# Last stage of an audio tower: where integers are made, how wide GELU reads, what GpSimd prepares, and how the stores are cut

### What is the reference?

```python
def _quant_per_tensor(x):
    scale = jnp.maximum(jnp.max(jnp.abs(x)), MIN_RANGE) / QP
    return (_ste_round(x / scale), scale)

def _qlinear(x2d, w, b):
    xq, sx = _quant_per_tensor(x2d)
    wq, sw = _quant_per_tensor(w)
    out = jnp.matmul(xq, wq.T) + b[None, :]
    return out * (sw * sx)
B, N, D = x.shape
h = _qlinear(x.reshape(-1, D), w1, b1)
h = jax.nn.gelu(h, approximate=False)
o = _qlinear(h, w2, b2)
return o.reshape(B, N, -1)
...
h = h + _L1_ffn_ref(_layernorm(h, axis=-1), L1_ffn_w1, L1_ffn_b1, L1_ffn_w2, L1_ffn_b2)
```

### Which lines change?

In the copy of the turned rows the shift back to integers is now done, so VectorE's separate pass (`integers`) is gone. GELU and the products before it work on groups of one, two, two and one chunks. GpSimd normalises and shifts the last two chunks and makes the bias rows. The second product goes tile by tile after the first chunk. VectorE shifts one half of the first chunk of `hid`. The stores take 4 tiles, the last four in twos, and each is cut into rows 0 to 111 and 112 to 124.

```diff
--- before.py
+++ after.py
...
         W1, W2, U, HID = range(4)
+        EVEN = TT // 16 * 16
+        STORES = [(t, t + 4) for t in range(0, NTILES - CT, 4)] + [(NTILES - 4, NTILES - 2), (NTILES - 2, NTILES)]
         UPB, HALF_K = 6, FC // 2
...
+        GROUPS_UP = ((0, 1), (1, 3), (3, 5), (5, 6))
+        UP = [(g, k) for g in range(len(GROUPS_UP)) for k in range(FC)]
+        TURN_AFTER = ((0, 0), (0, 4), (1, 0), (1, 4), (2, 1))
+        UP_BANK, bank = [], 0
+        for g, k in UP:
+            UP_BANK.append(bank)
+            bank += GROUPS_UP[g][1] - GROUPS_UP[g][0]
...
+        def wide(n):
+            g, _ = UP[n]
+            return GROUPS_UP[g][1] - GROUPS_UP[g][0]
+
+        def bank_taken_from(n):
+
+            last = UP_BANK[n] + wide(n) - 1 - UPB
+            return max([j for j in range(n) if UP_BANK[j] <= last], default=None)
         s = {n: m.sem(f"e_{n}") for n in names}
 
         block = stack.enter_context(nc.Block(no_gpsimd_drain=True))
@@ -2418,15 +2436,45 @@
             sp.dma_start(b2[:], io["L1_ffn_b2"].rearrange("(a d) -> a d", a=1).to_broadcast([BR, D])).then_inc(s["loaded"], 16)
...
             rows = out.rearrange("b (i p) d -> p (b i) d", p=TT)
-            for c in range(NCH):
-                sp.wait_ge(s["added"], CT * (c + 1))
-                sp.dma_start(rows[:, c * CT:(c + 1) * CT], h[:, c * CT:(c + 1) * CT]).then_inc(s["stored"], 16)
-            sp.wait_ge(s["stored"], 16 * NCH)
+            for first, last in STORES:
+                sp.wait_ge(s["added"], last)
+                for p0, p1 in ((0, EVEN), (EVEN, TT)):
+                    sp.dma_start(rows[p0:p1, first:last], h[p0:p1, first:last]).then_inc(s["stored"], 16)
+            sp.wait_ge(s["stored"], 16 * 2 * len(STORES))
 
         @block.gpsimd
         def _(pool):
...
             pool.memset(peak_p[:], 0.0).then_inc(s["zeroed"], 1)
             pool.memset(ones[:], 1.0).then_inc(s["zeroed"], 1)
+            for c in range(4, NCH):
+                for i in range(c * CT, (c + 1) * CT):
+                    pool.tensor_scalar(u[:, i], h[:, i, :], mv[:, i, 0:1], rstd[:, i:i + 1], ALU.subtract, ALU.mult)\
+                        .then_inc(s["normed_pool"], 1)
+                if c == 4:
+                    pool.wait_ge(s["scaled"], 1)
+                pool.wait_ge(s["normed_pool"], CT * (c - 3))
+                rows = u[:, c * CT:(c + 1) * CT, :]
+                pool.tensor_scalar(rows, rows, inv[:TT, U:U + 1], ROUND, ALU.mult, ALU.add).then_inc(s["u_shift_pool"], 1)
+            pool.wait_ge(s["loaded"], 48)
+            link(pool.tensor_scalar(b2_hi[:, 0], b2[:], 1.0, None, ALU.mult))
+            link(pool.tensor_tensor(b2_rest[:, 0], b2[:], b2_hi[:, 0], ALU.subtract))
+            link(pool.tensor_scalar(b2_hi[:, 1], b2_rest[:, 0], 1.0, None, ALU.mult))
+            link(pool.tensor_tensor(b2_rest[:, 1], b2_rest[:, 0], b2_hi[:, 1], ALU.subtract))
+            for k, part in enumerate((b2, b2_rest[:, 0], b2_rest[:, 1])):
+                src = part[:] if k == 0 else part
+                dst = b2_rest[:, 2] if k == 0 else part
+                link(pool.tensor_scalar(dst, src, pick[:, k:k + 1], None, ALU.mult))
+            link(pool.tensor_tensor(b2_rest[:, 0], b2_rest[:, 0], b2_rest[:, 2], ALU.add))
+            pool.tensor_tensor(b2_rows[:], b2_rest[:, 1], b2_rest[:, 0], ALU.add).then_inc(s["rows_ok"], 1)
+
         @block.scalar
         def _(act):
             def shift_u(c):
@@ -2436,26 +2484,30 @@
 
...
             act.wait_ge(s["scaled"], 1)
-            for c in range(4):
-                shift_u(c)
+            shift_u(0)
+            shift_u(1)
             act.wait_ge(s["biased"], 1)
-            for c in range(NCH):
-                for k in range(FC):
-                    act.wait_ge(s["up_mm"], c * FC + k + 1)
-                    act.activation(hid[:, k, c * CN:(c + 1) * CN], ps[:, (c * FC + k) % UPB, 0:CN], ACT.Gelu,
-                                   scale=out_scale[:, 0:1], bias=b1s[:, k:k + 1]).then_inc(s["gelu"], 1)
-                if c + 4 < NCH:
-                    shift_u(c + 4)
+            for n, (g, k) in enumerate(UP):
+                c0, c1 = GROUPS_UP[g]
+                b0 = UP_BANK[n] % UPB
+                act.wait_ge(s["up_mm"], n + 1)
+                act.activation(hid[:, k, c0 * CN:c1 * CN].rearrange("p (c n) -> p c n", n=CN), ps[:, b0:b0 + c1 - c0, 0:CN],
+                               ACT.Gelu, scale=out_scale[:, 0:1], bias=b1s[:, k:k + 1]).then_inc(s["gelu"], 1)
+                if n in (1, 5):
+                    shift_u(2 + n // 5)
             act.wait_ge(s["scaled"], 2)
             for c in range(NCH):
-                for half in range(2):
+                for half in range(2 if c else 1):
                     rows = hid[:, half * HALF_K:(half + 1) * HALF_K, c * CN:(c + 1) * CN]
                     act.activation(rows, rows, ACT.Copy, scale=inv[:, HID:HID + 1], bias=ROUND).then_inc(s["q_shift"], 1)
 
         @block.tensor
         def _(pe):
             def turn(c):
-                pe.wait_ge(s["u_int"], c + 1)
+                if c < 4:
+                    pe.wait_ge(s["u_shift"], c + 1)
+                else:
+                    pe.wait_ge(s["u_shift_pool"], c - 3)
...
             peak(U, peak_p)
             turn(0)
-            for c in range(NCH):
-                pe.wait_ge(s["u_ready"], c + 1)
-                for k in range(FC):
-                    n = c * FC + k
-                    if n >= UPB:
-                        pe.wait_ge(s["gelu"], n - UPB + 1)
-                    for kc in range(KC):
-                        mm = pe.matmul(ps[:, n % UPB, 0:CN], w1T[:, kc, k * P:(k + 1) * P], uT[:, kc, c * CN:(c + 1) * CN],
-                                       start=kc == 0, stop=kc == KC - 1)
-                    mm.then_inc(s["up_mm"], 1)
-                    if k == HALF_K - 1 and c + 1 < NCH:
-                        turn(c + 1)
+            for n, (g, k) in enumerate(UP):
+                c0, c1 = GROUPS_UP[g]
+                if k == 0:
+                    pe.wait_ge(s["u_ready"], c1)
+                before = bank_taken_from(n)
+                if before is not None:
+                    pe.wait_ge(s["gelu"], before + 1)
+                for kc in range(KC):
+                    for c in range(c0, c1):
+                        mm = pe.matmul(ps[:, UP_BANK[n] % UPB + c - c0, 0:CN], w1T[:, kc, k * P:(k + 1) * P],
+                                       uT[:, kc, c * CN:(c + 1) * CN], start=kc == 0, stop=kc == KC - 1)
+                mm.then_inc(s["up_mm"], 1)
+                if (g, k) in TURN_AFTER:
+                    turn(1 + TURN_AFTER.index((g, k)))
             peak(HID, peak_hid)
-            pe.wait_ge(s["gelu"], NCH * FC)
+            pe.wait_ge(s["gelu"], len(UP))
             pe.wait_ge(s["scaled"], 2)
             pe.wait_ge(s["rows_ok"], 1)
             pe.wait_ge(s["zeroed"], 2)
-            for c in range(NCH):
-                for half in range(2):
-                    pe.wait_ge(s["q_ready"], 2 * c + half + 1)
-                    for i in range(CT):
-                        if c >= 2 and half == 0:
-                            pe.wait_ge(s["added"], (c - 2) * CT + i + 1)
-                        acc = ps[:TT, CT * (c % 2) + i, 0:D]
-                        if half == 0:
-                            pe.matmul(acc, ones[:], b2_rows[:], start=True, stop=False)
-                        for k in range(half * HALF_K, (half + 1) * HALF_K):
-                            mm = pe.matmul(acc, qh[:, c % 2, k, i * TT:(i + 1) * TT], w2T[:, k, :], start=False,
-                                           stop=k == FC - 1)
-                        if half == 1:
-                            mm.then_inc(s["down_mm"], 1)
+            def tile(c, i, half):
+                acc = ps[:TT, CT * (c % 2) + i, 0:D]
+                if half == 0:
+                    if c >= 2:
+                        pe.wait_ge(s["added"], (c - 2) * CT + i + 1)
+                    pe.matmul(acc, ones[:], b2_rows[:], start=True, stop=False)
+                for k in range(half * HALF_K, (half + 1) * HALF_K):
+                    mm = pe.matmul(acc, qh[:, c % 2, k, i * TT:(i + 1) * TT], w2T[:, k, :], start=False, stop=k == FC - 1)
+                if half == 1:
+                    mm.then_inc(s["down_mm"], 1)
+
+            for half in range(2):
+                pe.wait_ge(s["q_ready"], half + 1)
+                for i in range(CT):
+                    tile(0, i, half)
+            for c in range(1, NCH):
+                pe.wait_ge(s["q_ready"], 2 * c + 2)
+                for i in range(CT):
+                    tile(c, i, 0)
+                    tile(c, i, 1)
 
         @block.vector
         def _(dve):
@@ -2534,61 +2594,63 @@
                     dve.tensor_scalar(u[:, i], h[:, i, :], mv[:, i, 0:1], rstd[:, i:i + 1], ALU.subtract, ALU.mult)\
                        .then_inc(s["normed"], 1)
 
-            def integers(c):
```

(117 more changed lines are left out.)

### What does the profiler show before the change?

The page is one execution under the profiler, slowest core; times in us unless marked ns, Lnnn a source line. Parts: engine busy times, 40 slices in busy tenths (PEclk is TensorE's granted clock), DMA queues, the critical chain, the costliest instruction groups (busy, mean ns, idle before and its releaser), DMA issues. The chain is left out here.

```text
span 1660.0 us, 27954 instructions
## 1 busy us (share of the span) xinstructions
PE 1407.9 (85%) x10126; PEld 1078.8 (65%) x10126; DVE 1093.1 (66%) x2433; ACT 705.6 (43%) x1437; POOL 321.2 (19%) x243
## 2 busy tenths in 40 slices
PE   4578777989889889898698999998688999899676
PEld 3467776565665665654587888877665666666436
DVE  5676664767777667682564443577586687858596
ACT  1223131345455455355353554444324444334385
POOL 1111111233043034110100000756112230300000
PEclk8779897899999999999798999999889999999887
DMA  4000015224145135131711332424246352520002
GB/s 142 1 1 1 1 55 152 57 103 132 30 138 135 30 122 148 57 103 62 211 34 65 103 103 74 128 75 141 69 106 198 88 168 58 166 60 2 4 1 74
DMA packets 102584, 141.04 MB, mean 85 GB/s; under 512 B 30467, under 2 KB 91372, under 8 KB 102444
## 3 DMA queue, kind: packets, MB, share of 16 engines
q1 hardware_dynamic: 85644, 120.67, 24.6%
q0 software_dynamic: 12672, 13.45, 3.0%
q10 hardware_dynamic: 4134, 5.13, 1.1%
HBM read 77.27 MB, written 61.27 MB: 83 GB/s over the span
## 5 line engine op out<-in xcount | busy, mean ns | idle before, releaser
L1298 ACT ACTIVATE b_probs<-b_ps 125x500 f32<-125x500 f32 (+1 forms) x352 | 189.5, 569 | 132.0 <-PE b_ps L1159 119.3
L1562 DVE TENSOR_REDUCE b_neg<-b_ps 125x1 f32<-125x500 f32 (+3 forms) x304 | 180.9, 641 | 44.4 <-PE b_ps L1123 36.5
L1298 ACT ACTIVATE d_probs<-d_ps 125x504 f32<-125x504 f32 (+1 forms) x176 | 100.5, 589 | 150.4 <-PE d_ps L1159 137.6
L1118 PE MATMUL b_ps<-b_k_st,b_q_st 96*125 96x500 bf16 (+3 forms) x512 | 145.1, 346 | 21.5 <-DVE b_neg L1562 8.7
L1154 PE MATMUL b_ps<-b_q_st,b_k_st 99*125 99x500 bf16 (+3 forms) x512 | 142.8, 335 | 6.7 <-ACT b_probs L1298 6.4
L1562 DVE TENSOR_REDUCE d_neg<-d_ps 125x2 f32<-125x504 f32 (+2 forms) x176 | 115.0, 674 | 44.0 <-PE d_ps L1123 43.4
L1118 PEld LDWEIGHTS b_ps<-b_k_st,b_q_st 96*125 96x125 bf16 x512 | 65.5, 149 | 64.7 <-DVE b_neg L1562 27.0
L1154 PEld LDWEIGHTS b_ps<-b_q_st,b_k_st 99*125 99x125 bf16 x512 | 64.6, 144 | 52.2 <-ACT b_probs L1298 31.2
L2211 POOL DMA_INDIRECT c_rows<-scratch_slot_out,slot x48 | 65.0, 1355 | 164.2 <-DMA scratch_slot_out<-c_obufs 150.6
L1178 PE MATMUL b_ps<-b_probs,b_v_ext 125*32 125x238 f32 (+6 forms) x1408 | 94.0, 379 | 0.2
L141 PE MATMUL c_ps<-c_ew_hi,c_g_hi 128*128 x216 | 79.2, 367 | 5.3 <-DVE h L2227 3.4
(11 more groups left out here) (383 smaller groups left out, 3816.8 us busy)
## 6 DMA issues: line engine op xcount, KB each, us to landing
scratch_stacks<-b_part SPq DMA_DIRECT2D x48, 375.0 KB, 4.0
scratch_stacks<-d_part SPq DMA_DIRECT2D x48, 375.0 KB, 4.1
b_q_st<-scratch_stacks SPq DMA_DIRECT2D x16, 562.5 KB, 5.1
b_k_st<-scratch_stacks SPq DMA_DIRECT2D x16, 562.5 KB, 7.3
d_q_st<-scratch_stacks SPq DMA_DIRECT2D x16, 562.5 KB, 4.8
d_k_st<-scratch_stacks SPq DMA_DIRECT2D x16, 562.5 KB, 6.5
c_xrows<-scratch_slots SPq DMA_DIRECT2D x54, 128.0 KB, 2.1
c_ew_raw<-in_L_ffn_ew_dram SPq DMA_DIRECT2D x24, 256.0 KB, 6.3
```

Source lines behind the costliest of these rows:

```text
L1118: mm = pe.matmul(out[:, k], q_st[0:STACK, q_heads(g).start + h0 + k, i * TT:(i + 1) * TT], k_st[0:STACK, hh, k0:k0 + n], start=k == 0, sto ...
L1298: act.activation(dst, second_out(x, unit), ACT.Exp).then_inc(c["exp"].sem, 1)
L1562: dve.tensor_reduce(dst, ps[:TT, bank, 0:per * n].rearrange("p (m n) -> p m n", n=n), AX_X, ALU.max, negate=True).then_inc(c["maxed"].sem, 1)
```

### What were the times without the change?

| what | us |
|---|---|
| median of 3 runs (1662.94 to 1666.9) | 1665.42 |
| the profiled execution's time | 1661.76 |
| its span in the profile | 1660.0 |
| last stage begins (first VectorE instruction) | 1567.56 |
| first copy of turned rows begins | 1576.83 |
| first product of the first weights begins | 1578.09 |
| last maximum over `hid` ends | 1619.27 |
| scale of `hid` known, ScalarE begins to shift `hid` | 1621.28 |
| first store issued | 1632.02 |
| last group of additions (1.79 us) begins | 1649.94 |

### What did the forecast say?

Only the last stage changes, bounded in turn by VectorE to the largest hidden value, TensorE through the second product, and the stores; 5.1 + 4.6 = 9.7 us off 1665.4 gives 1656.0 with a little lost, range 1652 to 1661.

### What happened to the run time?

Faster: a run takes 0.65% less time than it did.

The changed kernel takes 1653.86 us (median of 5 runs, 1652.96 to 1657.87) against 1666.9 us for the kernel before on the same chip: ratio 0.9935, 95% interval 0.9909 to 0.996. The medians lie 13.0 us apart; by the ratio it is 10.8 us less, between 6.7 and 15.2. Forecast were 1656.0 us and 9.7 us less.

The account below looks back on a forecast made before the run.

Parts of the forecast that it names:

- The stores would no longer queue: End of last stage: stores stop queueing, so the tail after the last addition shrinks by another 4.6 us.
- The tail would shrink from 8.3 to 3.7 us: From the last addition to the end of the span: 8.3 us falls to about 3.7, a gain of 4.6.
- The largest hidden value would be known 4.7 us earlier: Last stage, first part: VectorE's gapless 33.3 us become about 29.1, begun near 1585.2, ending at 1614.5 instead of 1619.3.
- The last addition would come 5.1 us earlier: Second product on TensorE: starts about 5 us earlier, last addition ends near 1646.6; 5.1 us in the sum.
- ScalarE doesn't set this end: First part: GELU reading two banks saves ScalarE about 4 of 32.6 us, but VectorE sets the end.
- The first product would begin 1.5 us earlier: Start of last stage: integer pass and its wait leaving VectorE, plus a shorter start, bring it some 1.5 us forward.
- GpSimd's chunks would be ready near 16 us into the stage: GpSimd's four normalisations and a shift per chunk take 7.6 us; both chunks ready near 1583.5, before their turns.
- The second product would take as long as before: Second product: TensorE has 3.95 us per chunk after a slow first chunk, whatever the order of tiles.
- It would end slower if the clock stayed at half through the paired products: First products: TensorE at half clock takes some 7 us more than ScalarE's 8.7, time near 1670; chance of slower 0.03.

Follow-up runs that it names:

- integers_back: Changed kernel with VectorE's separate integer pass before each turn put back, plain copies, and the fourth group of normalisations before the first copy; ratio 0.9959.

### Why was the prediction right?

The time, 1653.86 us, lies in the stated range of 1652 to 1661, 2.1 us under the 1656.0 forecast. The main cause is the one named: the last stage became 11.4 us shorter, 5.4 of them after the last addition, by stores that no longer queue, and 4.9 before the largest hidden value is known, by work taken from VectorE. Some of the closeness is luck: about 1 us of the profiles' difference is a clock that happened to rise early, and a few terms of the sum were off and cancelled, as said below.

- **The stores would no longer queue, if a third of the DMA engines busy meant 5 of 16 and 112 rows took all 16.** Right, and shown three ways. The new stores put alone into the kernel before left its additions where they were and shortened the stage by 5.1 us (ratio 0.9973). The changed kernel with stores over all 125 rows again had a stage 8.0 us longer, 6.7 of it after the last addition, at a level 120 GB/s. With the cut at row 62 it had 20 us more, at 48 GB/s for long stretches. The packets in flight show the engines: 5 at 120 GB/s in the kernel before (share 0.34), 2 at 48 GB/s with the cut at 62 (0.14) and 9 in its bursts (0.57 to 0.60), 16 in the changed kernel, where the share reaches 1.00 for half a us, at 268 GB/s, which is 17 GB/s for each of 16. That 125 rows were split into equal parts over 5 was a guess in the prediction; the four row counts 125, 62, 63 and 112 with their 5, 2, 9 and 16 engines agree with it; what other row counts give is open. The two requests of a store did not run side by side: with the cut at 62 the packets took 40.6 us from first to last, where the 62-row requests alone would need 31.7 (an estimate, 1.52 MB at 48 GB/s).
- **The tail would shrink from 8.3 to 3.7 us.** It fell to 2.8, so this term was 0.9 us short of what it gave; the prediction doesn't say how it came to 3.7.
- **The largest hidden value would be known 4.7 us earlier, because VectorE alone sets that end.** 4.87 measured. The reductions began 17.16 us into the stage (forecast: 17.7) and took 29.7 us with three copies between them and 0.4 us of waiting (forecast: 29.1). The forecast took three integer passes and one group of normalisations off a gapless stretch of 33.3 us. That gives about 30, not 29.1; the rest is a copy of turned rows, 1.1 us, that the new order puts ahead of the reductions and that the forecast didn't name. The separate integer pass, put back with one more group of normalisations ahead of the first copy, made the value come 5.4 us later, more than its own 0.6 us a time, since VectorE then also waits for ScalarE's shifts; how much the order alone costs is open. The hand-over of two chunks to GpSimd is worth about 0.5 us, known to some 0.3, not the 2.6 us of normalisations that it takes from VectorE: given back, half of them fit into VectorE's idle time.
- **The last addition would come 5.1 us earlier.** 5.94 in the profiles. The forecast went from 4.7 to "about 5" and 5.1 without a term for the difference. From the last reduction to the first second-weight product it measured 5.32 us against 5.41, so having VectorE shift half of the first chunk gave 0.1 us at most; the rest above 4.87 is the clock, below.
- **ScalarE doesn't set this end, and the wide GELU saves it about 4 us.** It saved 3.8 (32.6 to 28.8 us). The rest is half right. ScalarE didn't set the end before, but after VectorE was relieved it would have: with GELU by single chunks in the changed kernel the value came 1.16 us later, behind an unbroken row of 38 GELUs at 0.66 us.
- **The first product would begin 1.5 us earlier.** 1.12. Beside GpSimd's first normalisations VectorE's small product over 48 columns took 0.47 us, and 0.21 us without them; without them the first product came another 0.3 us earlier.
- **GpSimd's chunks would be ready near 16 us into the stage.** The second was ready at 15.0, out of wrong terms that cancel: the first four normalisations took 7.35 us together instead of 4.8, because one of them took 3.45 us, and the shift took 1.1 us instead of 2.8.
- **The second product would take as long as before.** It took 26.05 us from its first matmul to the last addition, against 27.03. The change need have no part in this 1 us. Once the clock is up, both kernels take 3.95 us per chunk, and the difference is when TensorE's granted clock rises from 0.50 to 1.00: 5.25 us after the first of these products in the before and 3.25 us after it in the changed kernel. With only the stores different from the changed kernel, over all 125 rows, the same products began at 1618.02 us, the clock rose after 6.0 us, and they took 27.35 us. The view by windows of 1 us of that execution, TensorE (us, busy and count, granted clock, DMA share, GB/s):

```profile
1618.00:1619.00 1.00, 0.98 (x5) 0.50 0.06 16
...
1622.00:1623.00 1.00, 1.00 (x7) 0.50 0.00 0
1623.00:1624.00 1.00, 1.00 (x6) 0.50 0.00 0
1624.00:1625.00 1.00, 1.00 (x11) 0.94 0.00 0
```

  and the same view of the changed kernel, whose products began at 1626.01 us:

```profile
1626.00:1627.00 1.00, 0.99 (x5) 0.50 0.00 0
1627.00:1628.00 1.00, 1.00 (x7) 0.50 0.06 16
1628.00:1629.00 1.00, 1.00 (x6) 0.50 0.00 0
1629.00:1630.00 1.00, 1.00 (x9) 0.77 0.00 0
```

  So, as an estimate, about 10.4 of the 11.4 us between the two profiles belong to the change; the ratio of the runs gives 10.8.
- **It would end slower if the clock stayed at half through the paired products.** It did not: the granted clock was 1.00 from 1589.2 us, before the first pair, to 1615 us, after the last first-weight product.

The bias rows on GpSimd and the second product's order by tiles were not tried alone, and what each is worth is open.

### What carries over to other kernels?

When the last stores show a level rate and a fraction of the DMA engines' share that is a simple ratio, look at the row count of the request before its size: a cut that made 112 of 125 rows a request of their own freed 5.1 us in an otherwise unchanged kernel, and moving it to row 62 cost 20. When an engine is relieved, ask at once which one stands just behind it, and whether the helper runs in time that the first engine idled anyway. Where earlier stages scatter by more than the effect, compare the stage by its own landmarks.

### What did the runs show of the hardware?

- A store's rate went by its row count: 125 rows 120 GB/s, 62 rows 48 GB/s, 63 rows 173 to 190 GB/s in windows of 1 us, 112 with 13 rows up to 287 GB/s in a slice of 0.6 us, all in pieces of 1 KB. The packets in flight were 5, 2, 9 and 16 in the median. With 5 and 2 engines busy each moved 24 GB/s; with all 16 busy, 268 GB/s in half a us, it was 17 GB/s each. Where the last two stores over 125 rows had 2 tiles each, the rate was 92 to 115 GB/s.
- Some instructions of VectorE and GpSimd took longer side by side. Seven of GpSimd's eight normalisations of a tile took 1.21 to 1.39 us. The other one began at 1575.26 us, 0.6 us before VectorE's gapless row of eight normalisations, and ended at 1578.72, 0.2 us after that row: 3.45 us, while VectorE's eight still came every 0.32 us. The same instruction took 3.46 us in integers_back. VectorE's next two groups of four took 1.69 and 1.79 us beside GpSimd in the changed kernel against 1.38 in the before, and one took 2.48 in another order. Why, no run here shows.
- The time from the first second-weight product to the rise of the clock was 3.25, 3.25, 4.25, 5.25, 5.25, 6.0, 6.0 and 6.0 us in the eight profiled executions (to the begin of the quarter us in which the granted clock rose). In the three of them in which TensorE had the same instructions it was 3.25, 3.25 and 6.0 us. In each TensorE had stood idle for 3.8 to 3.9 us before the first product and worked without a gap after it. The later rise moved the end of the additions by up to 1.3 us.
